# Layer normalisation of the dense end, between the hop gathers: variance and reciprocal once per node, the root spread over features by ScalarE and TensorE

### What is the reference?

```python
def _layernorm(x, axis=-1, eps=1e-05):
    m = jnp.mean(x, axis=axis, keepdims=True)
    v = jnp.var(x, axis=axis, keepdims=True)
    return (x - m) / jnp.sqrt(v + eps)
...
h = jnp.maximum(_layernorm(x, axis=-1), 0.0)
x = x + _L2_gnn_ref(h, edge_index)       # three hops; a node without edges keeps h / 4
h = jnp.maximum(_layernorm(x, axis=-1), 0.0)
x = x + _L3_gnn_ref(h, edge_index, edge_attr_16, ...)
# in _L3_gnn_ref, behind the sums over the edges:
h2 = jnp.concatenate([x, agg], axis=1)
h2 = jnp.maximum(h2 @ w2a + b2a, 0.0)
return h2 @ w2b + b2b
```

### What does the change do?

The squares of a block become the stationary operand of four matmuls (one for each 125 nodes) against four columns of `mean`, so the variance comes once per node, as 125x16, in the same PSUM bank as the centred values. VectorE adds epsilon and takes the reciprocal of these 16 columns. ScalarE takes the root of the reciprocal, reading each value 32 times, into a 125x512 tile; TensorE turns it in four transposes to 128x500. ScalarE also applies the ReLU to the centred values into SBUF in an instruction of its own, and VectorE multiplies the two. The order in which TensorE issues the parts of a slot changes with it.

```diff
--- before.py
+++ after.py
@@ -1399,23 +1399,26 @@
 def dense_begin(nc, g, c):
 
     sb = g["sb"]
-    s = sems(c, nc, "de", "gotat yi0 yi1 xi0 xi1 oo0 oo1 y3 x1 cen1 sq1 var1 sd1 rs1 h1 x2 cen2 sq2 var2 sd2 rs2 h2 pa ga pb gb o o2 ot oc")
+    s = sems(c, nc, "de", "gotat yi0 yi1 xi0 xi1 oo0 oo1 y3 x1 cen1 rl1 sq1 var1 ve1 rc1 rt1 sd1 h1 x2 cen2 rl2 sq2 var2 ve2 rc2 rt2 sd2 h2 pa ga pb gb o o2 ot oc")
     flat = g["basis"][:, :, :, :].rearrange("p d r k -> p (d r k)")
 
     def half(n):
         return g["HDW"][:, 4 * n:4 * n + 4, 1, 0:NP]
     d = {"s": s, "yi": [flat[:, n * NB:(n + 1) * NB] for n in (0, 1)], "xi": [flat[:, n * NB:(n + 1) * NB] for n in (2, 3)],
-         "y": half(0), "x": [half(1), half(2), half(3)], "sq1": half(4), "sq2": half(5), "sd1": half(6), "sd2": half(7), "h1": half(8),
+         "y": half(0), "x": [half(1), half(2), half(3)], "sq1": half(4), "sq2": half(5), "rl1": half(6), "rl2": half(7), "h1": half(8),
          "h2": [half(9), half(10)], "ga": half(11), "gb": sb(c, "gb", [P, 4, NP])[:, :, :], "o": sb(c, "o", [P, 4, NP])[:, :, :],
          "ot": sb(c, "ot", [NP, 2, Q, 4, F])}
-    for n in ("cen1", "cen2"):
-        d[n] = g["psum"](c, n, [P, BANK])
+    for l in (1, 2):
+        d[f"rt{l}"] = sb(c, f"rt{l}", [NP, 4 * Q, F])
+        d[f"ve{l}"] = sb(c, f"ve{l}", [NP, 4 * Q])
+        d[f"rc{l}"] = sb(c, f"rc{l}", [NP, 4 * Q])
+        d[f"cen{l}"] = g["psum"](c, f"cen{l}", [P, BANK])
     return d
 
 
 def dense_banks(g, c, d):
 
-    return d | {n: g["psum"](c, n, [P, BANK]) for n in ("var", "pab", "po")}
+    return d | {n: g["psum"](c, n, [P, BANK]) for n in ("sd", "pab", "po")}
 
 
 def five(t):
@@ -1440,9 +1443,52 @@
         e.dma_start(outv[i], d["ot"][:, k].rearrange("p q n f -> p q (n f)")).then_inc(s[f"oo{k}"], 16)
 
 
+def dense_variance(e, g, d, l, i):
+
+    s = d["s"]
+    e.wait_ge(s[f"rl{l}"], i + 1)
+    e.wait_ge(s[f"sq{l}"], i + 1)
+    for n in range(4):
+        mm = e.matmul(d[f"cen{l}"][0:NP, n * Q:(n + 1) * Q], d[f"sq{l}"][:, n, :], g["mean"][:, 0:P:F], start=True, stop=True)
+    mm.then_inc(s[f"var{l}"], 1)
+
+
+def dense_spread(e, g, d, l, i):
+
+    s = d["s"]
+    e.wait_ge(s[f"rt{l}"], i + 1)
+    for n in range(4):
+        mm = e.transpose(d["sd"][:, n * NP:(n + 1) * NP], d[f"rt{l}"][:, n * Q:(n + 1) * Q, :], g["ident"][0:NP, 0:NP])
+    mm.then_inc(s[f"sd{l}"], 1)
+
+
+def dense_inverse(e, g, d, l, i):
+
+    s = d["s"]
+    e.wait_ge(s[f"var{l}"], i + 1)
+    e.tensor_scalar(d[f"ve{l}"][:, :], d[f"cen{l}"][0:NP, 0:4 * Q], LN_EPS, None, ALU.add).then_inc(s[f"ve{l}"], 1)
+    e.wait_ge(s[f"ve{l}"], i + 1)
+    after(e, s[f"rt{l}"], i)
+    e.reciprocal(d[f"rc{l}"][:, :], d[f"ve{l}"][:, :]).then_inc(s[f"rc{l}"], 1)
+
+
+def dense_root(e, g, d, l, i):
+
+    s = d["s"]
+    e.wait_ge(s[f"rc{l}"], i + 1)
+    after(e, s[f"sd{l}"], i)
+    e.activation(d[f"rt{l}"][:, :, :], bc(d[f"rc{l}"][:, :], F), ACT.Sqrt).then_inc(s[f"rt{l}"], 1)
+
+
 def dense_tensor(e, g, d, t):
 
     s, BD = d["s"], g["BD"]
+    i = due(t, 4)
+    if i is not None:
+        dense_variance(e, g, d, 1, i)
+    i = due(t, 8)
+    if i is not None:
+        dense_variance(e, g, d, 2, i)
     i = due(t, 15)
     if i is not None:
         e.wait_ge(s["o2"], i + 1)
@@ -1465,26 +1511,23 @@
         e.wait_ge(s["h2"], i + 1)
         after(e, s["gb"], i)
         e.matmul(d["pab"][:, 0:NB], BD["w2aA"], d["h2"][i % 2], start=True, stop=True).then_inc(s["pa"], 1)
-    i = due(t, 8)
-    if i is not None:
-        e.wait_ge(s["sq2"], i + 1)
-        e.wait_ge(s["sd1"], min(i + 2, BLOCKS))
-        e.matmul(d["var"][:, 0:NB], g["mean"], d["sq2"], start=True, stop=True).then_inc(s["var2"], 1)
+    i = due(t, 9)
+    if i is not None:
+        e.wait_ge(s["h1"], min(i + 2, BLOCKS))
+        dense_spread(e, g, d, 2, i)
     i = due(t, 7)
     if i is not None:
         e.wait_ge(s["x2"], i + 1)
-        after(e, s["h2"], i)
+        after(e, s["ve2"], i)
         e.matmul(d["cen2"][:, 0:NB], g["centre"], d["x"][i % 3], start=True, stop=True).then_inc(s["cen2"], 1)
-    i = due(t, 4)
-    if i is not None:
-        e.wait_ge(s["sq1"], i + 1)
-        after(e, s["sd1"], i)
-        after(e, s["sd2"], i - 1)
-        e.matmul(d["var"][:, 0:NB], g["mean"], d["sq1"], start=True, stop=True).then_inc(s["var1"], 1)
+    i = due(t, 5)
+    if i is not None:
+        after(e, s["h2"], i - 1)
+        dense_spread(e, g, d, 1, i)
     i = due(t, 3)
     if i is not None:
         e.wait_ge(s["x1"], i + 1)
-        after(e, s["h1"], i)
+        after(e, s["ve1"], i)
         e.matmul(d["cen1"][:, 0:NB], g["centre"], d["y"], start=True, stop=True).then_inc(s["cen1"], 1)
 
 
@@ -1509,24 +1552,24 @@
         e.activation(d["ga"], five(d["pab"]), ACT.Relu, bias=V["b2aA"]).then_inc(s["ga"], 1)
     i = due(t, 8)
     if i is not None:
-        e.wait_ge(s["var2"], i + 1)
-        after(e, s["h2"], i)
-        e.activation(d["sd2"], five(d["var"]), ACT.Sqrt, bias=V["eps"]).then_inc(s["sd2"], 1)
+        dense_root(e, g, d, 2, i)
+    i = due(t, 4)
+    if i is not None:
+        dense_root(e, g, d, 1, i)
     i = due(t, 7)
     if i is not None:
         e.wait_ge(s["cen2"], i + 1)
         after(e, s["var2"], i)
         e.activation(d["sq2"], five(d["cen2"]), ACT.Square).then_inc(s["sq2"], 1)
-    i = due(t, 4)
-    if i is not None:
-        e.wait_ge(s["var1"], i + 1)
-        after(e, s["h1"], i)
-        e.activation(d["sd1"], five(d["var"]), ACT.Sqrt, bias=V["eps"]).then_inc(s["sd1"], 1)
+        after(e, s["h2"], i)
+        e.activation(d["rl2"], five(d["cen2"]), ACT.Relu).then_inc(s["rl2"], 1)
     i = due(t, 3)
     if i is not None:
         e.wait_ge(s["cen1"], i + 1)
         after(e, s["var1"], i)
         e.activation(d["sq1"], five(d["cen1"]), ACT.Square).then_inc(s["sq1"], 1)
+        after(e, s["h1"], i)
+        e.activation(d["rl1"], five(d["cen1"]), ACT.Relu).then_inc(s["rl1"], 1)
     i = due(t, 2)
     if i is not None:
         k = i % 2
@@ -1537,6 +1580,12 @@
 def dense_vector(e, g, d, t):
 
     s, V = d["s"], g["V"]
+    i = due(t, 4)
+    if i is not None:
+        dense_inverse(e, g, d, 1, i)
+    i = due(t, 8)
+    if i is not None:
+        dense_inverse(e, g, d, 2, i)
     i = due(t, 13)
     if i is not None:
         e.wait_ge(s["o"], i + 1)
@@ -1545,16 +1594,15 @@
     i = due(t, 9)
     if i is not None:
         e.wait_ge(s["sd2"], i + 1)
-        e.reciprocal(d["sd2"], d["sd2"]).then_inc(s["rs2"], 1)
-        e.wait_ge(s["rs2"], i + 1)
+        e.wait_ge(s["rl2"], i + 1)
         after(e, s["pb"], i - 1)
-        e.scalar_tensor_tensor(d["h2"][i % 2], five(d["cen2"]), 0.0, d["sd2"], ALU.max, ALU.mult).then_inc(s["h2"], 1)
+        e.tensor_tensor(d["h2"][i % 2], five(d["sd"]), d["rl2"], ALU.mult).then_inc(s["h2"], 1)
     i = due(t, 5)
     if i is not None:
         e.wait_ge(s["sd1"], i + 1)
-        e.reciprocal(d["sd1"], d["sd1"]).then_inc(s["rs1"], 1)
-        e.wait_ge(s["rs1"], i + 1)
-        e.scalar_tensor_tensor(d["h1"], five(d["cen1"]), 0.0, d["sd1"], ALU.max, ALU.mult).then_inc(s["h1"], 1)
+        e.wait_ge(s["rl1"], i + 1)
+        after(e, s["x2"], i)
+        e.tensor_tensor(d["h1"], five(d["sd"]), d["rl1"], ALU.mult).then_inc(s["h1"], 1)
         e.wait_ge(s["h1"], i + 1)
         after(e, s["o2"], i - 2)
         after(e, s["cen2"], i - 2)
```

### What did one profiled run look like?

How to read it: one execution, slowest core, us unless ns; L and a number is a source line. 1 busy time by engine, 2 the same in 40 slices (tenths; PEclk the granted TensorE clock), 3 DMA queues, 4 the chain that set the end, 5 groups by cost and what they waited for, 6 DMA issues and landing times. The chain is left out here.

```text
span 4542.8 us, 45858 instructions
## 1 busy us (share of the span) xinstructions
PE 2796.7 (62%) x11009; PEld 1576.9 (35%) x11009; DVE 3301.8 (73%) x7249; ACT 1459.5 (32%) x3159; POOL 2647.4 (58%) x2658
## 2 busy tenths in 40 slices
PE   1655554455467764777647776555477677578753
PEld 1544443222223233323333333333133233256643
DVE  2767674766689998999888888656588688767521
ACT  1555553333322222333223332223234334223221
POOL 4788876777711126555466665766455355477476
PEclk9555555667789998999989999655688788889876
DMA  7333332343322211444214442599674463389300
GB/s 188 54 50 47 49 50 45 101 106 102 97 73 65 67 53 38 64 67 68 51 36 72 71 67 53 43 64 65 65 83 77 57 81 72 52 38 37 17 11 10
DMA packets 371099, 284.81 MB, mean 63 GB/s; under 512 B 127330, under 2 KB 369924, under 8 KB 370151
## 3 DMA queue, kind: packets, MB, share of 16 engines
q0 software_dynamic: 92896, 35.52, 23.4%
q1 hardware_dynamic: 275678, 229.23, 17.4%
q10 hardware_dynamic: 2264, 17.12, 1.1%
HBM read 165.54 MB, written 132.81 MB: 66 GB/s over the span
## 5 line engine op out<-in xcount | busy, mean ns | idle before, releaser
L202 POOL DMA_INDIRECT gx<-runs,ptrI x800 | 757.2, 946 | 489.2 <-issue 219.2
L1143 PE MATMUL py<-Wl,TT 128*128 128x512 f32 x1200 | 623.6, 623 | 30.1 <-DVE prod L1233 30.1
L1090 POOL TENSOR_TENSOR zv<-zv,yz 128x500 f32<-128x500 f32 x150 | 186.6, 1244 | 607.5 <-DVE zv L1220 490.3
L189 POOL DMA_INDIRECT gx<-runs,ptrI x400 | 381.8, 954 | 140.7 <-issue 95.3
L1233 DVE TENSOR_TENSOR prod<-py,cf 128x512 f32<-128x512 f32 x600 | 409.7, 683 | 21.6 <-PE py L1143 18.5
L1242 DVE TENSOR_REDUCE msg<-prod 128x32 f32<-128x512 f32 x600 | 408.5, 681 | 20.6
L681 POOL DMA_INDIRECT table<-av,ai x200 | 324.7, 1623 | 113.4 <-issue 56.7
L1143 PEld LDWEIGHTS py<-Wl,TT 128*128 128x128 f32 x1200 | 206.2, 201 | 239.0 <-ACT TT L1177 95.2
L174 DVE RECIPROCAL sd<-sd 128x256 f32<-128x256 f32 (+1 forms) x150 | 222.4, 1483 | 55.5 <-ACT sd L111 53.3
L1177 ACT COPY TT<-ptt 128x512 f32<-128x512 f32 x150 | 87.9, 586 | 537.0 <-PE ptt L1134 537.0
L297 POOL DMA_INDIRECT HDW<-in_x,inI x200 | 205.9, 1029 | 90.9 <-issue 60.1
(11 more groups left out here) (389 smaller groups left out, 7501.1 us busy)
## 6 DMA issues: line engine op xcount, KB each, us to landing
yz<-yf SPq DMA_DIRECT2D x150, 250.0 KB, 2.9
yf<-zv SPq DMA_DIRECT2D x150, 250.0 KB, 2.4
runs<-ag SPq DMA_DIRECT2D x300, 64.0 KB, 1.5
gx<-runs,ptrI POOLq DMA_INDIRECT x1200, 5.4
row<-srcflat SPq DMA_DIRECT2D x200, 64.0 KB
xi<-xsd SPq DMA_DIRECT2D x100, 128.0 KB, 10.5
table<-in_x ACTq DMA_DIRECT2D x1, 12500.0 KB, 42.7
tb<-table SPq DMA_DIRECT2D x50, 250.0 KB
```

What stands on the lines that cost most here:

```text
L189: e.indirect_dma_start(dst[:, k, q, :], None, src, index_column(table, i, q)).then_inc(s[f"got{k}"], 16)
L202: e.indirect_dma_start(dst[:, r, q, :], None, src, index_column(table, i, q)).then_inc(s[f"got{r}"], 16)
L1090: e.tensor_tensor(zv[:, k], zv[:, k], yz[:, k], ALU.add).then_inc(s["zy"], 1)
L1143: e.matmul(py[bank[q]][:, :], TT[:, k, q, :], Wl[:, :, :], start=True, stop=True).then_inc(s["y"], 1)
```

### What were the times without the change?

| what | value |
|---|---|
| median of 3 runs | 4579.04 us (4578.92 to 4589.01) |
| the profiled execution, its own time / its span | 4544.6 us / 4542.8 us |
| whole span: busy PE / DVE / ACT / POOL | 2796.7 / 3301.8 / 1459.5 / 2647.4 us |
| 3240 to 3945 us (the two hop gathers): busy PE / DVE / ACT / POOL | 491.65 / 580.43 / 262.98 / 366.90 us of 705 |
| the same stretch: weight loads / granted TensorE clock | 209.19 us / 0.85 of full |
| same stretch: the two 128x500 reciprocals, 50 each | 164.0 and 163.6 us |
| same stretch: the two matmuls with `mean`, 50 each (two instructions each) | 54.3 and 53.3 us |

### What was predicted before the run?

With VectorE relieved, TensorE's program order and round trips were to bound a block: 7.3 us of round trips plus output, hidden, spread and VectorE steps, 12.95 against 13.23 us, 14 us less over 50 blocks; 4565 us, range 4500 to 4622.

### Faster or slower?

Change in run time: -0.48%.

| kernel | median us | range | ratio of after to before |
|---|---|---|---|
| before | 4579.04 | 4577.05 to 4589.01 (5 runs) | |
| after | 4562.76 | 4559.59 to 4571.24 (5 runs) | 0.9952, 95% interval 0.9937 to 0.9967 |

The changed kernel is 16 us faster. In a second session both were run again, and it was 0.9946 (0.9925 to 0.9967) of the kernel before. The two profiled executions shown here say the opposite: the span after is 4560.9 us, before it was 4542.8 us. That pair alone misleads. The traced execution of the kernel before was itself 34 us faster than its median, and stages that the change does not touch moved between the two traces: the first hop gather starts 16 us later in the trace of after. So the stretch of the two hop gathers has to be compared by itself.

The account below looks back on a forecast made before the run.

Parts of the forecast that it names:

- 0.28 us per block: Dense block: new loop of 12.95 us against 13.23 us before, 14 us less over 50 blocks.
- VectorE stops being the limit: Dense block on VectorE: 6.56 us of reciprocals go, an estimated 0.8 us comes, about 6.3 us remains and no longer binds.
- The new loop through TensorE and ScalarE: Dense block: TensorE's program order and the round trips it waits for set the pace, 12.95 us per block.
- The size of a round trip: Centring 1.1 us, square and ReLU 2 x 0.59, return 0.15, small variance matmuls 1.2; twice per block, 7.3 us.
- The other terms: Rest of the block's loop: output matmuls 1.7 us, hidden matmul 0.85, spread 0.7, VectorE's three steps with latency 2.4.
- a block up to 1 us shorter: Dense block: possible 1 us more gain if small loads and transposes of the gather blocks hide in the waits.
- the rival: TensorE idles twice per block, its clock falls, output matmuls run at half rate: loop 14.1 us, kernel 4622; slower 0.33.
- GpSimd's issue time of 10.0 us per block: Gathers on GpSimd: 8 x (0.947 + 0.30) = 10.0 us per block, otherwise waiting for VectorE.

### Why was the prediction right, and where its sum was not?

**The outcome and its main cause.** The kernel went from 4579.04 to 4562.76 us; 4565 was forecast, by 0.28 us per block over 50 blocks. The main cause is this: VectorE set the pace before, with two reciprocals of 3.28 us in a block of 13.2 us, and the change took them away, but it put in their place a chain through TensorE's program order with two round trips to ScalarE, which takes nearly as long. The number that shows it: with the two large reciprocals simply left out and nothing added (the layer norm is then not computed), the kernel takes 4509.82 us, 59 us less than before, and a block undisturbed by transfers takes 8.6 us. In the changed kernel such a block takes 11.9 us, or 13.5 us when its output matmuls run at the half clock. Of the 59 us that the relief is worth, 16 to 21 us are kept (the differences of the medians in two sessions).

**VectorE stops being the limit: right.** The prediction said that VectorE's work per block falls to about 6.3 us and no longer binds. In the trace it was 6.0 us (299.04 us over 50). Four small operations of 0.175 and 0.253 us make 0.86 us per block, against 0.8 forecast. With a useless 128x500 reciprocal of 3.22 us per block put back on VectorE, 161 us in all, the kernel took 0.9958 of the time of before instead of 0.9946, a difference within both intervals: it lies in a wait.

**The new loop through TensorE and ScalarE: right in kind.** Two runs shortened it without changing the work. With the variances in another PSUM bank, so that the small matmuls wait for the square and not for the ReLU as well, the kernel took 39.5 us less than the changed one. With the variances issued behind the output and hidden matmuls, so that TensorE has work while ScalarE squares, it took 41.7 us less. The round trip included the ReLU because the change writes the variances into the bank that ScalarE still reads. The Trainium skill, "PSUM — Partial Sum Buffer", section "PSUM bank collisions raise a hardware error", says that two engines must not be in one bank and quadrant at once, whatever the address. No run here shows such a collision. The traces show what the wait for the ReLU costs: TensorE idles 0.94 and 1.16 us ahead of the small matmuls with it and 0.55 us without, and a block at the full clock takes 11.86 us with it and 11.03 us without.

**The size of a round trip: wrong, too large.** The prediction took, in us, 1.1 for centring, 1.18 for square and ReLU, 0.15 for the way back and 1.2 for eight small matmuls, 7.3 us for the two rounds. In the block of 11.87 us the two rounds take 3.16 and 3.05 us, 6.21 together (3920.28 to 3923.44 and 3925.20 to 3928.25). Square and ReLU start 0.49 us apart and overlap, and the eight loads with their four-column matmuls take 0.89 us. The other terms held: output matmuls 1.76 (1.7), hidden matmul 0.93 (0.85), spread 0.63 (0.7), VectorE's three steps up to the next centring 2.33 (2.4). At the full clock the sum should have been 11.9 us and not 12.95. The prediction allowed for a block up to 1 us shorter, but for another reason, that small loads and transposes of the gather blocks hide in the waits.

**The clock: left out of the sum, named only as the rival.** The rival was that TensorE's idle time drops its clock and the output matmuls run at half rate, 14.1 us per block and a slower kernel. The half rate came true in part of the blocks. Before the output matmuls TensorE idles about 1 us and runs 0.9 us of four-column matmuls; in some blocks the two pairs then take 1.09 and 1.00 us (2.4 GHz), in others 1.98 and 1.85 us (1.2 GHz), which adds 1.67 us. Of 49 intervals between blocks, 22 and 25 in the two traces were under 12.9 us; 21 and 18 had their output matmuls at the half rate, and all of these took 13.55 us or more. The Trainium skill, "TensorE: Matmul & The Clock Gate", section "What's actually happening", describes a clock gate that leaves TensorE at the lower of these two levels when it has been idle; the two durations of the same instructions agree with two levels. Why one block runs at the half rate and the next does not stays open: TensorE's wait ahead of the small matmuls is 1.16 us in both kinds. The kernel before had the half rate as well, 1.87 and 1.70 us for the two pairs in a block of 13.23 us, hidden there behind VectorE's reciprocals; with these gone it lies on the path.

**How much of the match is luck.** The total came within 3 us of the forecast partly by luck. The round trips were put 1.1 us per block too high; the half rate, 1.67 us in 21 and 18 of 49 intervals or about 0.6 to 0.7 us on average, and the other longer blocks were put at nothing. The mean interval was 13.3 and 13.2 us without the one that spans the change of hops, against 13.2 and 13.6 us before (first and last start in the trace, less that one interval, over 48). It was thus 0.1 us longer in the first pair of traces and 0.4 us shorter in the second, so the 0.28 us per block is not confirmed by itself.

**What would bind next.** The prediction named GpSimd's issue time of 10.0 us per block as the nearest other need and said nothing of the transfers. The 10.0 us count eight gathers per block; 400 gathers over 164 slots are 7.3 per three slots, which makes 9.1 us. Single blocks went below both, 8.6 us without the reciprocals. What that kernel met instead, and the one with the variances behind the matmuls, is waits for transfers: for gathers and for the block's own loads together 268.5 and 183.1 us, against 95.8 us in the changed kernel's first trace. Their stretches took 690.8 and 689.9 us, where the kernel before took 744 and 758 and the changed one 742 and 736. The kernel in which only the ReLU was taken out of the wait came to 687.9 us too, but with blocks of 11.0 or 12.7 us and 92.8 us of such waits, so three like numbers are no proof of one floor. The DMA engines were busy for 0.86 to 0.92 of the windows of 155 to 165 us in the first two, against 0.39 to 0.78 in windows of 160 to 200 us before. That share alone shows no limit either:

```profile
...
3256.00:3416.00 160.00, 122.66 (x481) 73.38 (x481) 68.93 (x173) 68.40 (x134) 94.85 (x100) 0.81 0.91 71
...
```

```profile
...
3405.00:3560.00 155.00, 127.36 (x577) 76.31 (x577) 76.19 (x194) 80.25 (x160) 84.03 (x88) 0.92 0.90 93
...
```

The last two columns are the DMA share and GB/s: the changed kernel (first line) had a share of 0.91 at 71 GB/s, and the one with the variances behind the matmuls (second line) 0.90 at 93 GB/s. No run changed the transfers themselves, so that they bind next is argued from the waits, and which of them it is stays open.

**How sure the 16 us are.** The ratios of two sessions were 0.9952 and 0.9946, both clear of 1. In the pair of traces from one session the stretch was 21.8 us shorter and everything outside it the same within 1 us. About 4 us of it lie in the one interval that spans the change of hops (40.2 and 40.3 us before, 35.8 and 36.0 us after), which the prediction did not consider.

### What carries over to other kernels?

When the busiest engine is relieved, write down the loop that remains, in the program order of each engine, before counting the gain: here 5.5 us less of VectorE work per block (277 us over 50) became 0.3 to 0.4 us less time, and moving two calls in TensorE's order gave another 42 us. A step that runs at the half clock while another engine hides it belongs in the sum of the loop that remains. A wait for another engine's result belongs behind work that does not need it, and a result that shares a PSUM bank with one still being read waits for that read. Compare the stretch that the change touches in traces of one session; here two whole spans differed by 18 us in the wrong direction.

### What did the runs show of the hardware?

- An eight-load group (four fp32 matmuls of 125 columns of weights with 4 moving columns, two instructions each) took 0.89 us from its start to the next matmul, about 0.11 us per load. I had estimated 0.15.
- A pair of instructions of one 128x500 fp32 matmul took 1.09 us or 1.98 us in the same place of the same program, in both cases right behind the small matmuls and 1.16 us of idle time ahead of these. In the kernel with the variances moved behind, the output pair right behind the centring took 1.00 us in an undisturbed block, and 1.88 us in a block that began with 4.27 us of idle TensorE.
- Two ScalarE operations on 128x500 from one bank start 0.49 us apart while each shows 0.58 to 0.59 us, so a row of them costs less than the sum of the durations.
